# First experts of a transformer kernel: each token through its two experts only, in tiles sorted by expert

### What is the reference?

```python
logits = (x @ wt.T + repeat(g @ wg.T, s)) / 2
scores = softmax(logits)
topk_w, topk_idx = top_k(scores, 2)
topk_w = topk_w / (topk_w.sum(-1, keepdims=True) + 1e-20)
gp = leaky(einsum('th,ehm->etm', x, w_gate))          # leaky: x if x >= 0 else 0.01 * x
up = einsum('th,ehm->etm', x, w_up)
y_all = einsum('etm,emh->eth', gp * up, w_down)
y_sel = y_all[topk_idx, arange(T)[:, None], :]
y = (y_sel * topk_w[..., None]).sum(1)
p = leaky(x @ sw_gate) * (x @ sw_up) @ sw_down
return y + p                                          # feeds the first attention layer
```

### What was edited?

`stage_moe0` becomes one block. After the logits the two choices of each token are ranked within their experts by matmuls with triangular and all-ones matrices, and get slots in 39 tiles of 128 slots that hold one expert each. All ten experts' weights are loaded at the start. The tokens of a tile are gathered from the input in DRAM by an indirect transfer, turned, projected up with the tile's expert (its number read into a register), gated, turned again, projected down and stored to DRAM by slot. When all 39 results are stored, 32 indirect transfers fetch the two results of each token; VectorE scales and adds them. The shared pair runs dense over 512-token groups: group 0 around the sorting, groups 1 to 3 after the tiles. ScalarE copies its result into `Y`. The helpers `route_vector` and `route_buffers` go; the routing steps that they held are the same in the new VectorE program. The second block with the dense loop is removed whole. The sorting steps on VectorE and TensorE are those of `stage_moe1`.

```diff
+def stage_moe0(nc, m, d):
+
+    E, HM, K, TS = 8, 128, 2, EXPERT_TILES
+    NK = K * NT
+    ROWS, STORES, LEAD = 6, 4, 2
+    LEAK = 0.01
+    r = m.R
...
+    rows = [m.sb(f"moe0_rows{i}", [P, D], F32, r + 1024 * i) for i in range(ROWS)]
+    r += ROWS * 1024
+    rows_t = [m.sb(f"moe0_rows_t{i}", [P, DC, P], F32, r + 1024 * i) for i in range(2)]
...
+    result = [m.sb(f"moe0_result{i}", [P, D], F32, r + 1024 * i) for i in range(STORES)]
...
+    back = m.sb("moe0_back", [P, NT, K, D], F32, r)
...
+            for e in (E, E + 1) + tuple(range(E)):
+                loaded = weights if e < E else shared_weights
+                for i, name in enumerate(("moe0_gate", "moe0_up")):
+                    sp.dma_start(w_in[:, e, :, i, :], d[name][e].rearrange("(c p) n -> p c n", p=P)).then_inc(loaded, 16)
+                sp.dma_start(w_out[:, e, :], d["moe0_down"][e]).then_inc(loaded, 16)
+            for s in range(TS):
+                sp.wait_ge(kept, s + 1)
+                sp.dma_start(d["moe0_y"][s * P:(s + 1) * P, :], result[s % STORES][:, :]).then_inc(stored[s % STORES], 16)
+            for i in range(STORES):
+                sp.wait_ge(stored[i], 16 * len(range(i, TS, STORES)))
 
         @block.gpsimd
...
+            pool.wait_ge(listed, 1)
+            for s in range(TS):
+                if s >= ROWS:
+                    pool.wait_ge(row_turned, s - ROWS + 1)
+                nc.gpsimd.indirect_dma_start(rows[s % ROWS][:, :], None, tokens,
+                                             bass.IndirectOffsetOnAxis(ap=ids[:, s:s + 1], axis=0)).then_inc(gathered[s % ROWS], 16)
+            pool.wait_ge(placed, 1)
+            for i in range(STORES):
+                pool.wait_ge(stored[i], 16 * len(range(i, TS, STORES)))
+            for t in range(NT):
+                for c in range(K):
+                    j = c * NT + t
+                    nc.gpsimd.indirect_dma_start(back[:, t, c, :], None, d["moe0_y"],
+                                                 bass.IndirectOffsetOnAxis(ap=slot_u[:, j:j + 1], axis=0)).then_inc(back_in[t // 2], 16)
 
...
+            def shared_up(n):
+                for i in range(2):
+                    for part in range(2):
+                        for c in range(DC):
+                            last = nc.tensor.matmul(m.S[i][:, part * GRP:(part + 1) * GRP], w_in[:, E + i, c, part, :],
+                                                    m.XT[:, c, n * GRP:(n + 1) * GRP], start=(c == 0), stop=(c == DC - 1))
+                    last.then_inc(all_up, 1)
+
+            def shared_down(n):
+                pe.wait_ge(all_hidden, 2 * (n + 1))
+                for t in range(4):
+                    q = 4 * n + t
+                    if q >= 2:
+                        pe.wait_ge(all_out, q - 1)
+                    for i in range(2):
+                        last = nc.tensor.matmul(m.O[q % 2][:, 0:D], hid_all[2 * (n % 2) + i][:, t * P:(t + 1) * P], w_out[:, E + i, :],
+                                                start=(i == 0), stop=(i == 1))
+                    last.then_inc(all_down, 1)
+
+            pe.wait_ge(shared_weights, 96)
+            shared_up(0)
+            pe.wait_ge(hots, 1)
+            pe.wait_ge(made, CONSTANTS)
+            rank = m.O[1][:, 0:(NT + 1) * E].rearrange("p (t e) -> p t e", e=E)
+            nc.tensor.matmul(rank[:, 0:1, :], before[:, :], both[:, 0:1, :], start=True, stop=True)
+            for t in range(NT):
+                nc.tensor.matmul(rank[:, t + 1:NT + 1, :], ones[:, :],
+                                 both[:, t:t + 1, :].broadcast_to([P, NT - t, E]), start=(t == 0), stop=False)
+            nc.tensor.matmul(rank[:, 1:NT, :], before[:, :], both[:, 1:NT, :], start=False, stop=True).then_inc(ranked, 1)
+            for j in range(NK):
+                if j % NT == 0:
+                    pe.wait_ge(spotted, 2 + j // NT)
+                last = nc.tensor.matmul(sorted_bank, where_row[:, j, :], where_tile[:, j, :, :],
+                                        start=(j == 0), stop=(j == NK - 1))
+            last.then_inc(sorted_, 1)
+            shared_down(0)
+
+            def turn_rows(s):
+                pe.wait_ge(gathered[s % ROWS], 16 * (s // ROWS + 1))
+                if s >= 2:
+                    pe.wait_ge(row_copied, s - 1)
+                for c in range(DC):
+                    last = nc.tensor.transpose(m.T[s % 2][:, c * P:(c + 1) * P], rows[s % ROWS][:, c * P:(c + 1) * P], m.ident[:, :])
+                last.then_inc(row_turned, 1)
+
+            def project_up(s, e):
+                pe.wait_ge(row_copied, s + 1)
+                if s >= 2:
+                    pe.wait_ge(hidden, s - 1)
+                for c in range(DC):
+                    rhs = w_in[:, bass.ds(e, 1), c, :, :].rearrange("p e a n -> p (e a n)")
+                    last = nc.tensor.matmul(m.S[s % 2][:, 0:2 * HM], rows_t[s % 2][:, c, :], rhs, start=(c == 0), stop=(c == DC - 1))
+                last.then_inc(up, 1)
+
+            def turn_hidden(s):
+                pe.wait_ge(hidden, s + 1)
+                if s >= 2:
+                    pe.wait_ge(hidden_copied, s - 1)
+                nc.tensor.transpose(m.S[s % 2][:, GRP:GRP + P], hid[s % 2][:, :], m.ident[:, :]).then_inc(hidden_turned, 1)
+
+            def project_down(s, e):
+                pe.wait_ge(hidden_copied, s + 1)
+                if s >= 2:
+                    pe.wait_ge(kept, s - 1)
+                rhs = w_out[:, bass.ds(e, 1), :].rearrange("p e n -> p (e n)")
+                nc.tensor.matmul(m.O[s % 2][:, 0:D], hid_t[s % 2][:, :], rhs, start=True, stop=True).then_inc(down, 1)
+
+            def expert_of(s):
+                return nc.tensor.value_load(owner[0:1, s:s + 1], min_val=0, max_val=E - 1)
+
+            pe.wait_ge(all_out, 4)
+            pe.wait_ge(listed, 1)
+            pe.wait_ge(weights, 48 * E)
+            turn_rows(0)
+            turn_rows(1)
+            experts = {0: expert_of(0)}
+            project_up(0, experts[0])
+            for s in range(TS + 2):
+                if s + LEAD < TS:
+                    turn_rows(s + LEAD)
+                if s + 1 < TS:
+                    experts[s + 1] = expert_of(s + 1)
+                    project_up(s + 1, experts[s + 1])
+                if 1 <= s <= TS:
+                    turn_hidden(s - 1)
+                if s >= 2:
+                    project_down(s - 2, experts.pop(s - 2))
+            pe.wait_ge(hidden_copied, TS)
+            pe.wait_ge(kept, TS)
+            for n in range(1, NG):
+                if n >= 2:
+                    pe.wait_ge(all_hidden, 2 * n)
+                shared_up(n)
+                if n >= 2:
+                    shared_down(n - 1)
+            shared_down(NG - 1)
+
         @block.scalar
-        def _(act):
...
+            def keep_shared(n):
+                for t in range(4):
+                    q = 4 * n + t
+                    act_.wait_ge(all_down, q + 1)
+                    nc.scalar.copy(m.Y[:, q, :], m.O[q % 2][:, 0:D]).then_inc(all_out, 1)
+
+            def copy_rows(s):
+                act_.wait_ge(row_turned, s + 1)
+                if s >= 2:
+                    act_.wait_ge(up, s - 1)
+                nc.scalar.copy(rows_t[s % 2][:, :, :].rearrange("p c n -> p (c n)"), m.T[s % 2][:, 0:D]).then_inc(row_copied, 1)
+
+            def leak_shared(n):
+                for i in range(2):
+                    j = 2 * n + i
+                    act_.wait_ge(all_up, j + 1)
+                    if n >= 1:
+                        act_.wait_ge(all_gated, j - 1)
+                    nc.scalar.activation(leak_all[i][:, :], m.S[i][:, 0:GRP], ACT.Copy, scale=LEAK).then_inc(all_leaked, 1)
+
+            def leak_rows(s):
+                act_.wait_ge(up, s + 1)
+                if s >= 2:
+                    act_.wait_ge(gated, s - 1)
+                nc.scalar.activation(leak[s % 2][:, :], m.S[s % 2][:, 0:HM], ACT.Copy, scale=LEAK).then_inc(leaked, 1)
+
+            leak_shared(0)
+            keep_shared(0)
+            act_.wait_ge(listed, 1)
+            copy_rows(0)
+            copy_rows(1)
+            leak_rows(0)
+
+            def copy_hidden(s):
+                act_.wait_ge(hidden_turned, s + 1)
+                if s >= 2:
+                    act_.wait_ge(down, s - 1)
+                nc.scalar.copy(hid_t[s % 2][:, :], m.S[s % 2][:, GRP:GRP + P]).then_inc(hidden_copied, 1)
+
+            def keep(s):
+                act_.wait_ge(down, s + 1)
+                if s >= STORES:
+                    act_.wait_ge(stored[s % STORES], 16 * (s // STORES))
+                nc.scalar.copy(result[s % STORES][:, :], m.O[s % 2][:, 0:D]).then_inc(kept, 1)
+
+            for s in range(TS + 2):
+                if s + LEAD < TS:
+                    copy_rows(s + LEAD)
+                if s + 1 < TS:
+                    leak_rows(s + 1)
+                if 1 <= s <= TS:
+                    copy_hidden(s - 1)
+                if s >= 2:
+                    keep(s - 2)
```

(172 more changed lines are left out.)

121 lines of the change are left out of this document (41 added, 80 removed).

### Where does the old version spend its time?

How to read it: one execution, slowest core, us unless ns; L and a number is a source line. 1 busy time by engine, 2 the same in 40 slices (tenths; PEclk the granted TensorE clock), 3 DMA queues, 4 the chain that set the end, 5 groups by cost and what they waited for, 6 DMA issues and landing times. The chain is left out here.

```text
span 3390.5 us, 50330 instructions
## 1 busy us (share of the span) xinstructions
PE 3055.6 (90%) x17338; PEld 2117.3 (62%) x17338; DVE 1947.1 (57%) x4655; ACT 1551.8 (46%) x3708; POOL 289.9 (9%) x605
## 2 busy tenths in 40 slices
PE   7999799989999999855879999997999999959996
PEld 5555566654677777533457777775477777736764
DVE  3556455535676765785757777535477677442223
ACT  1110355542666664454446666524266666313332
POOL 0003000000011110000000000000011111002222
PEclk8998899989999999886989999998999999979998
DMA  1007433127344441010542222102734444341112
GB/s 39 19 14 161 52 47 47 14 74 222 114 140 130 145 134 46 1 29 2 156 121 80 70 82 69 41 2 74 222 117 148 120 144 136 117 145 34 33 34 90
DMA packets 233450, 293.70 MB, mean 87 GB/s; under 512 B 25502, under 2 KB 178334, under 8 KB 233073
## 3 DMA queue, kind: packets, MB, share of 16 engines
q1 hardware_dynamic: 229466, 280.39, 29.8%
q0 software_dynamic: 3744, 10.23, 1.0%
HBM read 222.01 MB, written 68.10 MB: 86 GB/s over the span
## 5 line engine op out<-in xcount | busy, mean ns | idle before, releaser
L2076 ACT ACTIVATE cond_p<-cond_p,cond_negm 128x128 f32<-128x128 f32 (+7 forms) x768 | 593.1, 775 | 419.9 <-DVE cond_negm L2107 419.2
L2057 PE MATMUL ps_o<-cond_pt,cond_v 128*64 128x256 f32 (+1 forms) x3840 | 480.5, 371 | 5.2 <-DVE attn_out L2143 0.5
L2035 PE MATMUL ps_s<-cond_k_high,cond_q_high 128*128 128x512 f32 (+3 forms) x1152 | 443.5, 391 | 15.9 <-DVE cond_negm L2107 7.7
L2107 DVE CUSTOM_DVE_ANT_0 cond_p<-ps_s,cond_side,cond_null_scores 128x128 f32<-128x128 f32 (+7 forms) x512 | 404.0, 811 | 32.2 <-PE ps_s L2037 26.1
L2037 PE MATMUL ps_s<-cond_k_both,cond_q_both 128*128 128x512 f32 (+3 forms) x1152 | 390.4, 351 | 0.0
L2047 PE MATMUL ps_t<-ident,cond_p 128*128 128x128 f32 x2304 | 350.5, 282 | 6.7 <-ACT cond_pt L2081 4.8
L2057 PEld LDWEIGHTS ps_o<-cond_pt,cond_v 128*64 128x64 f32 x3840 | 237.9, 136 | 168.5 <-issue 70.7
L2047 PEld LDWEIGHTS ps_t<-ident,cond_p 128*128 128x128 f32 x2304 | 251.0, 141 | 107.2 <-issue 78.4
L1179 ACT ACTIVATE attn_pt<-ps_t 128x512 f32<-128x512 f32 (+3 forms) x384 | 172.7, 490 | 251.3 <-PE ps_t L1140 196.8
L2035 PEld LDWEIGHTS ps_s<-cond_k_high,cond_q_high 128*128 128x128 f32 x1152 | 222.7, 193 | 49.3 <-DVE cond_negm L2107 20.1
L2115 DVE COPY cond_pt<-ps_t 128x512 f32<-128x512 f32 (+1 forms) x240 | 140.3, 585 | 167.3 <-PE ps_t L2047 165.5
(11 more groups left out here) (430 smaller groups left out, 4782.9 us busy)
## 6 DMA issues: line engine op xcount, KB each, us to landing
mqa_q_halves<-cond_q_cut SPq DMA_DIRECT2D x96, 512.0 KB, 5.8
cond_q_both<-mqa_q_halves SPq DMA_DIRECT2D x384, 128.0 KB, 3.3
cond_q_high<-mqa_q_halves SPq DMA_DIRECT2D x192, 128.0 KB, 2.9
cond_side<-in_fside_16xSxS SPq DMA_DIRECT2D x32, 512.0 KB, 7.3
moe_experts<-in_L_ffn_W SPq DMA_DIRECT2D x16, 1024.0 KB, 12.3
cond_side<-in_fside_16xSxS SPq DMA_DIRECT2D x32, 448.0 KB, 5.8
cond_side<-in_fside_16xSxS SPq DMA_DIRECT2D x32, 384.0 KB, 5.1
cond_side<-in_fside_16xSxS SPq DMA_DIRECT2D x32, 320.0 KB, 4.6
```

The costliest lines, as they stand in the source:

```text
L2035: nc.tensor.matmul(m.S[k % 2][:, lo:hi], c32(a.Q1[i][:, h, s * P:(s + 1) * P]), c32(a.K1[:, keys]), start=True, stop=False)
L2057: last = nc.tensor.matmul(sums[u % ON][h * HD:(h + 1) * HD, s0 * P:2 * P], a.V[:, b * QB + kb, :], PT[c % PT_SLOTS][:, (2 * h + s0) * P:(h ...
L2076: nc.scalar.activation(p, p, ACT.Exp, bias=negm[u % SMALL][:, r:r + 1], scale=-1.0, accum_out=rsum[u % SMALL][:, r:r + 1]).then_inc(exped, 1)
L2107: nc.vector.tensor_tensor_reduce(out=probs(u, r, 0, q + 1), in0=m.S[k % 2][:, 0:L], in1=toep_back(u, h, L) if cosine else a.side[h][:, SID ...
```

### How fast was the old version?

| | before |
|---|---|
| time, median of 3 runs | 3386.78 us (3385.25 to 3392.4) |
| time of the profiled execution | 3392.3 us |
| its span | 3390.5 us |
| mean granted TensorE clock | 0.944 |
| TensorE matmul busy | 3055.6 us (90%) |
| VectorE busy | 1947.1 us (57%) |
| ScalarE busy | 1551.8 us (46%) |
| GpSimd busy | 289.9 us (9%) |

### What happened to the run time?

Run time went down by 2.2%.

| | before | after |
|---|---|---|
| time, median | 3386.02 us (3383.03 to 3392.4, 4 runs) | 3309.23 us (3299.75 to 3315.65, 4 runs) |
| time of the profiled execution | 3392.3 us | 3299.75 us |
| its span | 3390.5 us | 3298.0 us |
| mean granted TensorE clock | 0.944 | 0.940 |
| TensorE matmul busy | 3055.6 us | 2958.7 us |

The kernel is faster by 76.8 us: the ratio is 0.9775, 95% interval 0.9758 to 0.9793. The forecast was 3317 us in a range of 3290 to 3350.

The account below looks back on a forecast made before the run. TensorE was taken to bound the replaced dense loop, ending at 268.5 us. Sorting to near 69 us, tiles to near 159 and 39 us of gather back end the stage near 198: 3386.8 - 70 = 3317 us, range 3290 to 3350.

Parts of the forecast that it names:

- The sorting: First expert stage, after the logits: 23.5 us to the first gather, about 7 us of shared work, tiles near 69 us.
- The tile loop: First expert stage: 39 tiles at 2.2 us, 86 us, plus 4 us to fill; last tile kept near 159 us.
- The gather back: End of first expert stage: 2.5 us to start, 32 transfers 31 us, landing 2.8, last sums 3; 39 us.
- the shared pair: Its other three groups: six dense jobs of 5.4 us, 32 us on TensorE, hidden under the gathers back.
- The stage's end: The first expert stage ends near 198 us instead of 268.5, 70 us earlier, and nothing after it changes.
- The rival: Tile loop as chained waits, 4.2 us a tile: loop 164 us, stage end near 276, kernel 3395; slower given chance 0.05.

### Why was the prediction right, and where its sum was off?

**The main cause.** The change takes 32 of 40 dense expert jobs off TensorE, which bounded the stage (busy 211 of the dense loop's 221 us), and puts 39 small tiles with 1.63 us of TensorE's work each in their place. The stage ends at 195.8 us instead of 268.5, 72.7 us earlier, and the kernel's median falls by 76.8 us (3386.0 to 3309.2). Two runs show that this is the cause. With the old kernel's dense loop cut from five passes to one, and nothing added, the kernel took 3205.3 us, 179.1 less, for a stage that ended 176.0 us earlier: a shorter first stage moves the end of the program one for one, within 3 us. And with each tile's projections up issued twice, a tile grew from 1.63 to 2.49 us, exactly the 0.86 us added, the stage by 35 us and the kernel from 3309.2 to 3348.4 us: the new loop's length is TensorE's work too. So about 179 us went away and about 102 us (179 - 77) came back as sorting, tiles and gathers.

**The sorting: right.** The prediction took the second expert stage's chain of 23.5 us from logits to first gather and put 7 us of shared work behind it: tiles near 69 us. They began at 70.2, with the first gather at 60.9, 23.0 us after the logits.

**The tile loop: mis-sized, too long.** The prediction added up 1.7 us of TensorE's work and then took 2.2 us a tile for gaps from ScalarE's four copies and a register load. There are no gaps: TensorE was busy 40.0 of 40 us in the middle of the loop, and a tile took 1.63 us. The last tile was kept at 137.2 us, not 159. Projecting two tiles ahead of the down projection hid every other engine: ScalarE was busy 26 of those 40 us, GpSimd 23. The program text showed that TensorE's waits name work of earlier steps; the price of the gaps had no row behind it.

**The gather back: mis-sized, too short, by two separate terms.** The forecast was 39 us from the last kept tile to the last addition; it took 58.6. First, the prediction multiplied 32 transfers by the 0.97 us that one instruction lasts. Back to back they start each 1.25 us, 0.30 us of it idle, 9 us more in all: with the shared work left out the stretch still took 46.8 us. That distance could have been read in the trace of the kernel before, where the second expert stage's first gathers start 1.25 us apart as well. Second, about 12 us that no row cited in the prediction showed: TensorE's completions reached ScalarE late, up to 15 us, while GpSimd issued the transfers without a break. So the shared pair did not hide under the gathers as forecast. Seven of the last two groups' eight tiles were projected down only from 184.0 us on.

**What makes the completions late.** With the same bytes read back by plain transfers and GpSimd idle, every copy followed its matmuls at once, the stretch took 38.0 us and the kernel 3288.1 us, 21.2 less. With the indirect transfers kept but a pause of 2.1 us behind every fourth, the copies were prompt as well, though the time stayed at 3309.3 us, since the transfers then took 61.6 us. With a wait that only kept GpSimd's queue short and left the pitch at 1.25 us, the copies were as late as before (stretch 59.3 us, 3305.9 us). With a clearing on GpSimd behind each transfer (1.34 us from start to start, 0.16 us idle) they were up to 20 us late. Traffic is no explanation: in the tile loop it was 164 GB/s, in the stretch 76, and behind its first ten us the loop had no late completion, with GpSimd idle 0.7 us in every 1.63. At the loop's start, where five gathers followed each other 1.25 us apart, ScalarE's step on the fourth tile came 1.3 us late. So the late completions go with indirect transfers issued 1.25 to 1.34 us apart, with no longer pause than 0.3 us. Whether it is the missing pause or the rate that counts was not separated: where indirect transfers ran and the completions were prompt, in the tile loop and in the run with the pauses, there were longer pauses and also fewer transfers (one in 1.63 and one in 1.73 us on the mean). By what path it holds up TensorE's matmuls or their semaphore updates stays open, as does why the first 15 us of such issuing behind the last tile did no harm.

It is also open whether taking the trace has a part in it. Where the completions are late the trace has lost most of its own records: of the 512 semaphore updates that the 32 transfers back make, 16 each, it holds 124, and 488 in the run with the pauses. Against that speaks that in the tile loop it holds only 207 of the 624 updates of the gathers, and there nearly all completions are prompt.

**Why the total came out close.** The loop was 23 us shorter than forecast and the stretch behind it 20 us longer. The stage's end, 198 us forecast and 195.8 measured, owes its closeness to these two errors of opposite sign, which is luck. The rival, a tile as a chain of waits at 4.2 us, did not come about. Of the 8 us from 3317 to 3309.2 this stage gives 2 to 3; the rest lies in what follows it, which differs between executions: behind this stage's end the profiled ones took from 3102 us (the new kernel) to 3122 us (the old one), and the four executions of the new kernel span 16 us.

### What carries over to other kernels?

Price a chain of instructions by the distance from one start to the next in a timeline, not by the duration of one: 32 transfers cost 1.25 us each, not 0.95, and the trace of the kernel before had it. Price a software-pipelined loop by its busiest engine if every wait in it names work of an earlier step, and look for gaps in a trace before adding a term for them. When GpSimd issues many indirect transfers in a row beside work that TensorE hands to another engine in small pieces, look at how long after the matmuls the next engine starts; here a pause of 2.1 us behind every fourth transfer made it prompt, and the time stayed the same, as the transfers were then the longer chain.

### What did the runs show of the hardware that was not expected?

- ScalarE started 2.7 to 15 us after the listed ends of TensorE's matmuls while GpSimd issued indirect transfers at a pitch of 1.25 us (up to 20 us at 1.34), and at once when GpSimd idled for 2.1 us in every 7 or issued nothing. At the start of the tile loop five gathers in a row were enough for 1.3 us. ScalarE's own signals were prompt in the same stretch: VectorE's additions started at 160.20 us, 0.04 us after ScalarE's copy (159.79 + 0.37) ended.
- GpSimd's small clearing of 0.22 us between two indirect transfers cost 0.09 us of pitch (1.34 against 1.25): the idle time there fell from 0.30 to 0.16 us.
- Reading a tile's expert number into a register of TensorE once per 1.63 us cost TensorE nothing that can be seen: it was busy 40.0 of 40 us.
